# A four-layer kernel on one core: late spread of the gap, mixed choice first, masks of one job inside the products, and convolution weights read with a step of two

## The edit

- The copy `h2w` is gone; PE reads the windows from `h2T` as weights, every second element.
- `spread` brings out the mixed choice (`k = 2`) first, then 0 and 1. The gap's part is a `spread_gap` of its own, after the beta unit of jobs 0, 3 and 5 and after one hidden unit of job 2. Its tanh on ACT comes before the choices are spread.
- `pair(1, ALPHA)` comes ahead of `forward(2, 1)`; `forward(3, 1)` comes behind `beta(3)` and the gap's spread; `turn_back` of jobs 1 and 4 moves later.
- DVE makes the seven masks of job 1 in one piece inside the products of chunk 2, and handles `post_alpha(1)` ahead of the other half's products. `long_apply(3)` goes ahead of job 4's first alpha slot.

```diff
-                ins = pe.matmul(at, h2w[:, n, u % 2, u // 2:u // 2 + P], wconv[:, tap, :], ...)
+                ins = pe.matmul(at, h2T[:, n, c * WIN + u:c * WIN + u + 2 * P - 1:2], wconv[:, tap, :], ...)
...
-                    act.wait_ge(h2_kept, c + 1)
-                    if c > 0:
-                        act.wait_ge(piece_done, (c - 1) * PIECES + BATCH)
-                    act.activation(h2w[:, :, :, :], h2T[:, :, ds(c * WIN, TAPS + WIN)].rearrange("p b (i q) -> p b q i", q=2), ACT.Copy).then_inc(window_placed, 1)
...
                 forward(1, 1)
+                gap_tanh(0)
                 spread(0)
                 beta(0)
+                spread_gap(0)
...
                 logits(1)
+                pair(1, ALPHA)
                 forward(2, 1)
-                pair(1, ALPHA)
+                gap_tanh(1)
                 spread(1)
-                hiddens(2)
+                hidden(2, 0)
+                spread_gap(1)
+                hiddens(2, 1)
...
                 hiddens(3, 0, 2)
-                turn_back(1)
+                hidden(3, 2)
...
-                hiddens(3, 2, HU)
+                hiddens(3, 3, HU)
+                gap_tanh(2)
                 tail(2, "f2")
                 tail(2, "halt")
                 spread(2)
+                turn_back(1)
+                beta(3)
+                spread_gap(2)
                 forward(3, 1)
-                beta(3)
...
                 spread(3)
+                beta(5)
+                spread_gap(3)
                 turn_back(4)
-
-                beta(5)
...
-                    for k in range(4):
+                    for k in (2, 0, 1):
                         count("spread", c, k)
+
+                def spread_gap(c):
+                    count("spread", c, 3)
...
-                products_now(dve, 2, 0, Xb, lambda: masks_first(1), ready=True)
-                masks_next(1)
-                masks_late(1)
+
+                def masks_of_first():
+                    masks_early(1)
+                    masks_late(1)
+
+                products_now(dve, 2, 0, Xb, ready=True, pause=masks_of_first)
                 products_late(dve, 2, 0, Xb)
                 pick(1)
                 post_beta(1)
+                post_alpha(1)
                 products_now(dve, 2, 1, Xb)
-                post_alpha(1)
...
-                post_alpha_slots(4, (0,))
                 long_apply(dve, 3)
-                post_alpha_slots(4, (1, 2))
+                post_alpha_slots(4)
```

More of the change, by code:

```diff
@@ L193, in two_layers, with project_time @@
         PIECES = BATCH + CC
-        def project_time(pe, dst, n, h):
+        def project_time(pe, dst, c, n, h):
             if h == 0:
@@ L201, in project_time @@
                 u = h + tap + 1
-                ins = pe.matmul(at, h2w[:, n, u % 2, u // 2:u // 2 + P], wconv[:, tap, :], start=False, stop=(h == HALVES - 1 and tap == TAPS - 1))
+                ins = pe.matmul(at, h2T[:, n, c * WIN + u:c * WIN + u + 2 * P - 1:2], wconv[:, tap, :], start=False, stop=(h == HALVES - 1 and tap == TAPS - 1))
             return ins
@@ L440, in two_layers @@
             h2T = sb("h2T", [P, BATCH, TAPS + SEQ], F32, st)
-            h2w = sb("h2w", [P, BATCH, 2, (TAPS + WIN) // 2], F32, st)
             wb = sb("wb", [P, W_OUT], F32, st)
@@ L549, in two_layers @@
             h2_kept = sem("h2_kept")
-            window_placed = sem("window_placed")
             piece_done = sem("piece_done")
@@ L728, in piece @@
                         if n == 0:
-                            pe.wait_ge(window_placed, c + 1)
+                            pe.wait_ge(h2_kept, c + 1)
                             pe.wait_ge(bias_split, 1)
@@ L737, in piece @@
                     else:
-                        ins = project_time(pe, piecebank[n % 2][:, :], n, h)
+                        ins = project_time(pe, piecebank[n % 2][:, :], c, n, h)
                         if h == HALVES - 1:
@@ L1115, in two_layers, with order @@
             block = s2.enter_context(nc.Block())
-            def order(turn, route_hidden, logits, spread, hidden, pair, shared, tail, last_pieces, forward, inverse, project_out, turn_back):
+            def order(turn, route_hidden, logits, gap_tanh, spread, spread_gap, hidden, pair, shared, tail, last_pieces, forward, inverse, project_out, turn_back):
                 def hiddens(j, lo=0, hi=HU):
@@ L1211, in order @@
                 hiddens(5, 2, HU)
+                gap_tanh(3)
                 tail(4, "f2")
@@ L1261, in numbers @@
                 skip = lambda *key: None
-                order(lambda c: count("turn", c), lambda c: count("route", c), lambda c: count("logits", c), spread, lambda j, e: count("hid", j, e),
+                order(lambda c: count("turn", c), lambda c: count("route", c), lambda c: count("logits", c), skip, spread, spread_gap, lambda j, e: count("hid", j, e),
                       pair, shared, lambda j, what, half=None: count("tail", j, what, half), skip, skip, skip, skip, skip)
@@ L1371, in spread @@
                     pe.wait_ge(S["picked"], c + 1)
-                    for k in range(3):
+                    for k in (2, 0, 1):
                         dst = bank(N["spread", c, k])
@@ L1486, in _ @@
                 pe.wait_ge(c_in, 4 * 16)
-                order(turn, route_hidden, logits, spread, hidden, pair, shared, tail, last_pieces, forward, inverse, project_out, turn_back)
+                skip = lambda *key: None
+                order(turn, route_hidden, logits, skip, spread, spread_gap, hidden, pair, shared, tail, last_pieces, forward, inverse, project_out, turn_back)
             @block.scalar
@@ L1508, in logits, with gap_tanh, spread @@
                     act.activation(lg[:, :, :].rearrange("p j e -> p (j e)"), src[:, 0:TILES * EXPERTS], ACT.Copy).then_inc(S["kept"], 1)
-                def spread(c):
+                def gap_tanh(c):
                     act.wait_ge(S["gap_ready"], c + 1)
                     act.activation(tg[c % 2][:, :], gap[c % 2][:, :], ACT.Tanh, scale=0.5).then_inc(S["tg_ready"], 1)
-                    for k in range(2):
-                        src = bank(N["spread", c, k])
-                        act.activation(idx(c)[:, k, :], src[:, :], ACT.Copy).then_inc(S["kept"], 1)
+                def spread(c):
                     if c >= 2:
@@ L1519, in spread, with spread_gap @@
                     act.activation(idxm[:, c % 2, :], src[:, :], ACT.Copy).then_inc(S["kept"], 1)
+                    for k in range(2):
+                        src = bank(N["spread", c, k])
+                        act.activation(idx(c)[:, k, :], src[:, :], ACT.Copy).then_inc(S["kept"], 1)
+                def spread_gap(c):
                     act.wait_ge(scal_set, 1)
@@ L1590, in _ @@
                 skip = lambda *key: None
-                order(turn, route_hidden, logits, spread, hidden, pair, shared, tail, last_pieces, forward, skip, skip, skip)
+                order(turn, route_hidden, logits, gap_tanh, spread, spread_gap, hidden, pair, shared, tail, last_pieces, forward, skip, skip, skip)
             @block.vector
@@ L1630, in mask, with masks_early @@
                         dve.wait_ge(S["full"], last_of(n // TILES_HM, 1 if n % TILES_HM < MIXED else 2))
-                    dve.wait_ge(S["kept"], N["hid", j, g + 1])
+                    dve.wait_ge(S["kept"], max(N["hid", j, g + 1], N["spread", JOBS[j][0], 2 if k == MIXED else int(k > MIXED)]))
                     dve.scalar_tensor_tensor(hm[:, seat(j, k), :], picked, cst[:, C_EG + g:C_EG + g + 1], h[:, g, :],
                                              ALU.is_equal, ALU.mult).then_inc(S["hm_ready"], 1)
-                def masks_first(j):
+                def masks_early(j):
                     c = JOBS[j][0]
                     mask(j, 0, idxm[:, c % 2, :], MIXED)
[L1638 to L1642, removed]
+                    for g in range(1, PAIRS):
                         mask(j, g, idx(c)[:, 0, :], g - 1)
                     mask(j, 1, idx(c)[:, 1, :], PAIRS)
-                def masks_early(j):
-                    masks_first(j)
-                    masks_next(j)
                 def masks_late(j):
@@ L1671, in post_beta @@
                     if rnd == 0:
-                        dve.wait_ge(S["kept"], N["ctl", j, 2, BETA, None])
+                        dve.wait_ge(S["kept"], max(N["ctl", j, 2, BETA, None], N["spread", c, 3]))
                         s.link(dve.tensor_tensor(sp[:, 1:3, :], sp[:, 1:3, :], alike(dmx[:, :]).to_broadcast([P, 2, TOK]), ALU.mult))
```

## The program it belongs to

```python
x = _layernorm(x + _L0_attn_ref(x, ...))   # recurrence over time, three projections, one output projection
x = _layernorm(x + _L0_ffn_ref(x, ...))    # fp8-rounded 128x128 linear layer
# third layer: projection, causal convolution with 4 taps, long convolution by FFT, gate, projection
xz = jnp.einsum('bld,ed->bel', hidden_states, W_in)
x, z = jnp.split(xz, 2, axis=1)
for j in range(4):
    xc = xc + conv_w[None, :, j, None] * xp[:, :, j:j + Lq]
y = irfft(rfft(silu(xc)) * rfft(k_ssm)) + x * D_skip
# fourth layer: top 2 of 8 experts and one shared expert, two rounds
top_p, top_i = jax.lax.top_k(softmax(logits), 2)          # weights of the two depend on the gap of their logits
for _ in range(2):
    hidden = gelu(einsum('tc,tch->th', ctx_e, w1[flat_idx]) + b1)
    ctrl = einsum('th,tho->to', hidden, w2[flat_idx]) + b2   # three parts: alpha, beta, gate
    v_next = sigmoid(alpha) * v - softplus(beta) * (x - mu); x_next = x + 0.1 * sigmoid(gate) * v_next
    integrated = integrated + halt * refined * integration_weight
```

## The kernel as it stood

| | before |
|---|---|
| median of 3 runs | 412.51 us |
| profiled execution | 412.61 us, span 410.2 us, granted clock 0.992 |
| PE / DVE / ACT / GpSimd busy | 94% / 80% / 47% / 8% of the span |
| L202, weight load of a convolution tap | 128 times, 190 ns each |
| L202, its matmul, 256 columns | 128 times, 380 ns each as recorded, eight in 1.89 us |
| chain that ended last, by engine | PE 67%, DVE 24%, ACT 4% |

### Profiler output for the unedited kernel

The page is one execution under the profiler, slowest core; times in us unless marked ns, Lnnn a source line. Parts: engine busy times, 40 slices in busy tenths (PEclk is TensorE's granted clock), DMA queues, the critical chain, the costliest instruction groups (busy, mean ns, idle before and its releaser), DMA issues.

```text
span 410.2 us, 4566 instructions
## 1 busy us (share of the span) xinstructions
PE 384.2 (94%) x1575; PEld 212.5 (52%) x1575; DVE 327.1 (80%) x670; ACT 192.9 (47%) x325; POOL 34.5 (8%) x48
## 2 busy tenths in 40 slices
PE   7787888999999999989999999999999999999993
PEld 3243456677966486444546454347445434443462
DVE  3899999997983997899998798997847871464575
ACT  3345668673136513555344485262257446225432
POOL 1024323221000000000000000000100000000002
PEclk9998999999999999999999999999999999999998
DMA  7500000040000000000000000000000000000001
GB/s 239 191 0 1 2 1 0 2 167 0 2 2 0 1 2 0 2 1 0 0 2 0 0 2 0 26 2 0 2 0 1 26 2 0 0 0 2 0 0 51
DMA packets 5031, 7.44 MB, mean 18 GB/s; under 512 B 1041, under 2 KB 3730, under 8 KB 4882
## 3 DMA queue, kind: packets, MB, share of 16 engines
q1 hardware_dynamic: 4176, 5.26, 3.7%
q10 hardware_dynamic: 834, 1.91, 1.3%
HBM read 6.12 MB, written 1.05 MB: 17 GB/s over the span
## 4 chain that ended last, share of the span: by engine, by line
PE 67%; DVE 24%; ACT 4%; issue 2%; DMA 1%; POOL 1%; SPq 0%; POOLq 0%; DVEq 0%; ACTq 0%
PE ring L1415 22%; PE ring L1397 7%; PE bankA L202 4%; PE ring L1410 4%; DVE e2v L982 3%; PE ring L1395 3%; PE ring L1433 2%; PE bankA L304 2%; PE timebank L300 2%; PE bankA L278 2%; PE timebank L304 2%; PE specbank L278 2%; PE ring L1448 2%; PE ring L1441 2%; PE ring L1435 2%
## 5 line engine op out<-in xcount | busy, mean ns | idle before, releaser
L1415 PE MATMUL ring<-hm,wc 128*128 128x512 f32 (+1 forms) x252 | 108.9, 581 | 1.2 <-DVE hm L1632 1.2
L1415 PEld LDWEIGHTS ring<-hm,wc 128*128 128x128 f32 x252 | 46.1, 190 | 62.5 <-issue 52.8
L1632 DVE SCALAR_TENSOR_TENSOR hm<-xtm,cst,h 128x512 f32<-128x512 bf16 x48 | 33.0, 745 | 0.8 <-ACT h L1536 0.8
L1536 ACT ACTIVATE h<-ring,vec 128x512 f32<-128x512 f32 x32 | 21.7, 692 | 18.5 <-PE ring L1397 18.4
L202 PE MATMUL bankA<-wconv,h2w 128*128 128x256 f32 x128 | 30.0, 380 | 0.0
L1548 ACT ACTIVATE gts<-ring 128x512 f32<-128x512 f32 (+1 forms) x18 | 9.9, 550 | 41.0 <-PE ring L1415 41.0
L202 PEld LDWEIGHTS bankA<-wconv,h2w 128*128 128x128 f32 x128 | 24.0, 191 | 3.2
L1545 ACT ACTIVATE sps<-ring 128x512 f32<-128x512 f32 x16 | 9.6, 597 | 26.6 <-PE ring L1415 26.6
L1410 PE MATMUL ring<-hm,wc 64*128 64x512 f32 (+1 forms) x84 | 20.6, 569 | 0.0
L1397 PE MATMUL ring<-zs,wc 128*128 128x512 f32 x40 | 20.4, 592 | 0.0
L1395 PE MATMUL ring<-zs,wc 128*128 128x512 f32 x40 | 20.4, 592 | 0.0
(11 more groups left out here) (285 smaller groups left out, 793.8 us busy)
## 6 DMA issues: line engine op xcount, KB each, us to landing
wc<-in_w_c SPq DMA_DIRECT2D x1, 1664.0 KB, 7.3
out<-xall SPq DMA_DIRECT2D x8, 128.0 KB, 1.9
cst<-in_const ACTq DMA_DIRECT2D x1, 838.5 KB, 8.0
wc<-in_x_feat SPq DMA_DIRECT2D x1, 768.0 KB, 9.4
wc<-in_k_time ACTq DMA_DIRECT2D x1, 512.0 KB
bconv<-in_bcast SPq DMA_DIRECT2D x1, 512.0 KB, 10.1
w32s<-in_w SPq DMA_DIRECT2D x1, 288.0 KB, 9.6
wc<-in_x_feat ACTq DMA_DIRECT2D x1, 256.0 KB, 3.9
```

What stands on the lines that cost most here:

```text
L1415: ins = pe.matmul(dst[:, at], wc[:, w:w + P], hm[:, seat(j, made + g - 1), at], start=False, stop=(g == PAIRS - 1))
L1536: act.activation(h[:, e - 1, :], src[:, :], ACT.Gelu, bias=vec[:, V_BE1 + e - 1:V_BE1 + e]).then_inc(S["kept"], 1)
L1632: dve.scalar_tensor_tensor(hm[:, seat(j, k), :], picked, cst[:, C_EG + g:C_EG + g + 1], h[:, g, :], ALU.is_equal, ALU.mult).then_inc(S["hm ...
```

## Timing with the edit

The kernel now needs 0.72% more time.

The kernel after takes 415.18 us (median of 20 runs, 413.72 to 419.04), the one before 412.92 us (median of 20 runs). The ratio is 1.0072, with a 95% interval of 1.0055 to 1.0089. One run of the kernel before took 562.43 us, and counts as slow; the ratio is taken from all the other runs, not from the two medians. The profiled execution took 414.36 us with a span of 412.2 us, 2.0 us more than the 410.2 us of before; spans of the unprofiled executions reach from 411.6 to 416.6 us, with granted clocks from 0.994 down to 0.975.

The account below looks back on a forecast made before the run. PE was taken to bound the second stage, with DVE's masks, norms and products setting the time where PE stands still. Gains of 3.2 us and losses of 3.3 us left nothing: 412.4 us, range 410.6 to 413.9.

Parts of the forecast that it names:

- gains of 3.2 us: Whole kernel: removed window copy, job 0 gap copies, job 1 masks and forward unit, earlier norm of chunk 3, together 3.2 us.
- losses of 3.3 us: Second stage: PE's wait before the inverse transform of chunk 2 and the job 3 reordering, together 3.3 us.
- The wait at the inverse transform: Chunk 2: job 1's alpha work delays the needed products; PE waits 1.9 us and the piece ends 0.5 us behind.
- At job 3 the estimate: Job 3: beta unit goes first, but its first mask ends only at 243.9; 1.4 us charged as loss.
- The gain at job 0: Job 0: PE's 0.75 us wait for the gap's copies nearly all goes, 0.7 us gained.
- The later gain, at the norm of chunk 3: Chunk 3: its earlier norm saves 0.4 us.
- even trade at job 5: Job 5: the same trade as at job 3, beta unit first, was held to be about even.
- The masks made in one piece and the forward unit: Job 1: PE's 1.16 us wait for masks goes, and 0.27 us at the forward unit.
- both new waits away: Second stage: if PE's two new waits stay away, the time is near 409.5 us.
- The copy's 0.67 us: First stage: one window copy stood on the chain, 0.67 us ahead of exponentials DVE waits for; it goes.
- The risk that was named: Weight reads with step two: at twice 190 ns, 12 us lost, 424 us; slower by over 0.3% had chance 0.25.

## Looking back

### Why the prediction was wrong

The forecast was no change, 412.4 us, since gains of 3.2 us and losses of 3.3 us would cancel. (From 412.51 us these terms give 412.6; the slip of 0.2 us changes nothing.) The measured ratio is 1.0072, 415.18 us against 412.92, outside the range of 410.6 to 413.9.

**Main cause.** The alpha work of job 1 (five VectorE operations, 6.1 us) was put ahead of the products that the inverse transform of chunk 2 reads. TensorE, which bounds this stage, then waits 2.6 us for them. In the profiled executions of two relatives of the kernel after (with the window copies put back, and with the wait of the first stage filled) the 32 matmuls behind this wait took 5.44 us at a granted clock of down to 0.50, in place of 3.73 us. With that one VectorE line put back, the ratio to the kernel before falls from 1.0072 to 1.0021; with that order of job 1 alone put into the kernel before (and the matching swap on TensorE), it rises to 1.0049. The second cause is the beta unit of job 3 ahead of the forward transform: its masks aren't ready, TensorE waits 1.6 us. With this put back too the ratio is 0.9993 (0.9982 to 1.0005, against 1.0004 to 1.0037), so the two account for all of the loss. The second was not tried by itself.

**What was right.** Both waits were named, at their places. The wait at the inverse transform was put at 1.9 us with a net delay of 0.5 us; it was 2.59 us, and from the refinement of job 0 (0.2 us behind) to the transform (1.1 us behind) the net delay was 0.9 us. At job 3 the estimate was 1.4 us; from there to the hidden units of job 4 the profiled execution lost 1.6 us (1.1 to 2.7). The gain at job 0 was put at 0.7 us and was 0.8 us (1.0 to 0.2 us behind). The later gain, at the norm of chunk 3, was put at 0.4 us with an even trade at job 5; the two together gave 0.7 us (2.7 to 2.0 us behind).

**The step that failed: a wait was priced at its own length.** "It waits 1.9 us, so that piece ends 0.5 us behind" took TensorE's matmuls to run at the same speed before and after a wait. The granted clock showed otherwise. In profiled executions it fell to 0.50 behind waits of 2.08 and 2.09 us (first stage, the kernel after and the one with the alpha line put back), 2.62 us (inverse transform, in two kernels) and 1.57 us (beta unit of job 3), and each time 1.5 to 1.7 us of TensorE's time went: eight tap matmuls took 3.48 in place of 1.95 us, the inverse transform 5.44 in place of 3.73. The Trainium skill, page "TensorE: Matmul & The Clock Gate", Part 1, says that the array's clock is passed at half or full rate by how busy the array has lately been; these traces agree, with granted clocks of 0.50 and 1.00. Not every such wait brought a fall: a wait of 2.09 us in the kernel with strided windows alone had none, nor had the 2.59 us wait in the profiled execution after.

The stages add up to that. Without a fall they come to 0.3 us behind, close to the forecast: 0.7 us gained by the missing copy (as measured with the first wait filled), 0.8 gained at job 0, 0.9 lost up to the inverse transform, 1.6 lost at job 3, 0.7 gained behind it. The three profiled executions with both new waits each had one such fall that cost time, and were 2.0 us behind (the kernel after), 2.1 (first wait filled) and 2.6 (copies put back, so without their 0.7). How often the clock falls in unprofiled executions is not shown. Their spans of 411.6 to 416.6 us go with mean granted clocks from 0.994 down to 0.975, which fits one or more falls; but none of the 20 was near the 410.5 us of the sum without a fall, and that stays open. Nor is a fall needed for a loss: with job 1's new order alone in the kernel before, the clock did not fall, and the wait of 2.04 us by itself cost 2.0 us.

**A gain that was counted too high.** The masks made in one piece and the forward unit were to win 1.4 us at job 1, and with both new waits away the kernel was forecast near 409.5 us, 3.0 us under the kernel before. With both waits away it measured 412.22 us against 412.35, and 408.7 against 410.0 us in the quickest spans. In its profiled execution the inverse transform starts 2.4 us earlier than before, but VectorE comes to the next job's masks no sooner (204.74 against 204.48 us), and some 20 us later TensorE is 0.4 us ahead, no more than the 0.5 us that it was ahead of job 1.

**The gain in the first stage came, and in some executions a fall took it back.** The copy's 0.67 us did come off ScalarE: with the windows alone the quickest execution had a span of 409.5 us against 410.2. But TensorE then reached its wait for the linear layer of chunk 1 sooner and waited 2.08 us in place of 1.38; in the profiled execution after, the clock fell there, and the stage ended 1.0 us later than before. With that wait filled the stage ended 0.7 us earlier than before. The ratio with the windows alone is 1.000 (0.9985 to 1.0015). My first reading of the trace, that the missing copies and this fall were a main part of the loss, did not hold over many executions: with the copies put back and all the rest kept, the ratio was 1.007, and with the wait filled by idle matmuls 1.0055.

**The risk that was named did not come.** A weight read with a step of two was feared at twice its load time. It took 196 ns in place of 190, still under its matmul's 216 ns. The Trainium skill, page "SBUF — State Buffer", section "Door 1: The DMA port swizzle", says that reads run at full speed as long as each 16-byte line is hit at least twice, which four-byte elements with a step of two still do; this trace agrees, to within 6 ns.

### What to carry to other kernels

On an engine that bounds a stage, moving work to close a 1 us gap is worth it only if no later consumer is starved: list what each moved operation now stands in front of. Here 6.1 us of VectorE work went in front of products that had been ready at 197.6 us for an inverse transform at 202.5, a reserve of 4.9 us that was also to shrink, since TensorE was to come earlier. Price a new wait of TensorE of about 2 us not at its length but at its length plus, in some executions, the 1.5 to 1.7 us that the matmuls behind it lose at half the clock. Count a gap closed on one engine as a gain only if the next thing that it waits for comes earlier too. And when a new wait's cost depends on the execution, judge by many executions: the one profile of the kernel after showed its fall in the first stage, behind a wait that the windows alone bring too, with no measured loss.

### What the runs showed of the hardware that was not expected

The granted clock fell to 0.50 behind waits of only 1.6 to 2.6 us, touching two or three of the 2 us stretches each time, in some executions and not in others of the same kind of wait. At the inverse transform 2.62 us fell in two profiles, 2.59 and 2.04 us did not. In the first stage 2.08 and 2.09 us fell once each, and did not once each. At the beta unit of job 3 1.57 us fell once, and waits of 1.55 to 1.56 us did not in three profiles. Filling one wait did not save the time in the profiled execution, since the other long wait fell in its place. What decides between the two outcomes was not tried.

Such a fall need not cost anything. The profiled execution of the kernel before has one as well, behind a wait of 2.38 us at 33 us; that of the kernel before with job 1's new order, whose first stage is the same, has none. Both reach the same work at 40.3 us, the first with a wait of 0.67 us there and the second with one of 2.36 us. The stretch and the line of the kernel before, then those of the other:

```profile
36.00:38.00 2.00, 2.00 (x3) 0.67 (x2) 2.00 (x2) 1.02 (x2) 1.18 (x1) 0.50 0.00 0
...
40.26 0.40 PE L786 MATMUL bankA<-kq,xq 128*128 128x128 bf16 x4 [0.67 <-DVE xq L1005]
```

```profile
36.00:38.00 2.00, 1.95 (x5) 0.56 (x3) 2.00 (x2) 1.00 (x3) 1.21 (x2) 1.00 0.00 0
...
40.31 0.40 PE L786 MATMUL bankA<-kq,xq 128*128 128x128 bf16 x4 [2.36 <-DVE xq L1005]
```
